# Values of four pairs of heads in one 512-column product per token chunk, the next batch's tokens two pairs before the batch ends

## The chip, the cores and the metric

The kernel runs on one core of a Trainium2 chip. The metric is the device time of one execution in microseconds (us); the median of several executions is compared. Engines: PE is TensorE (matmuls; its weight loads are shown as PEld), DVE is VectorE, ACT is ScalarE, POOL is GpSimd, SP is SyncE, which here issues nearly all plain transfers. The profile is one execution taken by the hardware profiler.

## What is computed

One transformer layer on 8 batches of 512 tokens with 128 features, in float32:

```python
x = x + attention(layernorm(x))       # 16 heads of 64, a relative position bias, softmax, output product
x = x + experts(layernorm(x))         # 16 experts of 512 hidden units, the best 4 of each token, softmax weights
```

The part that is changed is `v = split_heads(layernorm(x) @ Wv)`, with `Wv` of 128 by 1024, and the time at which the normalised tokens of the next batch become ready.

## The kernel before, in words

The 16 heads are worked as 8 pairs per batch, so attention has 64 steps, one for each pair (b, i) of batch b and pair i; step n = 8 b + i. After it come 79 blocks of 256 rows for the experts. Each engine has its own list of instructions, written out by hand in `step(b, i)` of that engine; engines meet through semaphores alone, and each engine works its list in order.

Products that need full precision are made of three matmuls (`three`, L1291): each operand is split into a high and a low part, and low x high, high x low and high x high are added up in PSUM. ACT makes a high part by a copy, DVE the low part by a subtraction.

A step of PE has this order (L1527 to L1577): `scores` of this pair (24 matmuls, four parts v of two heads); the transposes of parts 2 and 3 of the pair before (`weights_t`), with `project_out` of the pair before that between them; `project_v`, `project_q` and `project_k` for the next pair; `aside`, which in step 6 of a batch holds the four transposes of the next batch's tokens (`tokens_t`, L1284); `weigh_late` (L1387), the product of the values with parts 2 and 3 of the weights of the pair before; `aside_mid`; and `weigh_early` (L1399), the same with parts 0 and 1. Parts 0 and 1 take another way: DVE turns them in blocks (`turn_blocks`), SP writes them to DRAM (`pt_dram`) and reads them back transposed into `pt_d`; `weigh_early` of the next step waits for that read.

The values: `Wv` is worked in blocks of VW = 256 columns, which are two pairs. In each step `project_v` makes two of the four token chunks (128 tokens each) for one such block, 256 columns each, side by side in one PSUM bank (L1308). ACT copies that bank into `v_sb` (L880), which holds two blocks. So two pairs' values take two steps, and both are done a step before the first of the two pairs is weighed:

```python
for a in range(2):
    c = 2 * (i % 2) + a
    tok = slice(c * P, (c + 1) * P)
    mm = three(bank[:, a * VW:(a + 1) * VW], xnt_hi[:, tok], xnt_lo[:, tok],
               w_hi[2][:, cols], w_lo[2][:, cols])
```

In ACT's step (L935) the order is: the context copy, the exponentials of parts 0 and 1 with the copies of the turned weights between them, the exponential of part 2's first head, then the copy of the values, `queries_hi`, `keys_hi`, `tokens_hi` (in step 6), and the last three exponentials. In DVE's step (L1224): the score additions and minima, `turn_blocks` of parts 0, `early_extras` (in step 6 the four normalises of the next batch's tokens), part 3's scores, `extras` (in step 5 the last two stages of the routing of the batch before), `queries_lo`, `keys_lo`, `tokens_lo` (in step 6), `turn_blocks` of parts 1, and two reciprocals. POOL (L824) normalises the four parts by DVE's reciprocals and, from batch 1 on, issues the routing's 16 indirect scatters a batch between them (`SCATTER_AT`, L560: the first two behind parts 1 and 2 of step 5).

The transposed tokens `xnt_hi`, `xnt_lo` have one buffer. The next batch's are written in step 6, after the last products of this batch but before the first of the next, which are made in step 7.

At the start the weights are converted in two goes, the first 256 columns (`FIRST`) and the rest (`OTHERS`), in the order of L992 to L1010 on ACT and L1268 to L1277 on DVE.

Of the kernel before, what the change touches and what calls it, by code (L numbers as in the profile page):

```python
# [25 lines left out]
ALU = mybir.AluOpType  # L26
# [11 lines left out]
def layer_kernel(nc, x, wq, wk, wv, wo, rel_bias, onehot, ident, expert_no, before_tok, region, home_row, pad,  # L38
# [16 lines left out]
    VW = 2 * P  # L55
# [31 lines left out]
    with ExitStack() as ctx:  # L87
# [67 lines left out]
        xnt_hi = sb("xnt_hi", [P, S], F32R, attn)  # L155
        xnt_lo = sb("xnt_lo", [P, S], F32R, attn)
# [102 lines left out]
        FIRST, OTHERS = slice(0, VW), slice(VW, H * DH)  # L259
# [605 lines left out]
        def _(act):  # L865
            def tokens_hi(n):
                act.wait_ge(xt_rdy, n + 1)
                act.activation(xnt_hi[:], aside_bank[:], ACT.Copy).then_inc(xhi_rdy, 1)
# [124 lines left out]
            weights_hi(0, FIRST)  # L993
# [6 lines left out]
            weights_hi(1, FIRST)  # L1000
            tokens_hi(0)
            act.wait_ge(ld_w[2], 16)
            weights_hi(2, FIRST)
            act.wait_ge(far_cp, 1)
            act.activation(far_strips(0, 0, 2), far_bias(0, 0, 2), ACT.Copy).then_inc(far_rdy, 1)
            weights_hi(0, OTHERS)
            keys_hi(0, 0, ps_s[2])
            queries_hi(0, 0, ps_o)
            weights_hi(1, OTHERS)
            weights_hi(2, OTHERS)  # L1010
# [4 lines left out]
        def _(dve):  # L1015
            def tokens_lo(n):
                dve.wait_ge(xhi_rdy, n + 1)
                dve.tensor_tensor(xnt_lo[:], aside_bank[:], xnt_hi[:].bitcast(F32), ALU.subtract).then_inc(xlo_rdy, 1)
# [120 lines left out]
            def late_extras(b, i):  # L1139

                if (b, i) == (0, 0):
                    weights_lo(2, OTHERS, 6)
# [81 lines left out]
            def step(b, i):  # L1224
# [17 lines left out]
                if i == NPR - 2 and b < LAST:  # L1242
                    tokens_lo(b + 1)
# [24 lines left out]
            weights_lo(0, FIRST, 1)  # L1268
            dve.wait_ge(far_cp, 1)
            dve.tensor_copy(far_strips(1, 0, 2), far_bias(1, 0, 2)).then_inc(far_rdy, 1)  # L1270
            weights_lo(1, FIRST, 2)
# [11 lines left out]
        def _(pe):  # L1283
# [14 lines left out]
            def project_k(i, bank):  # L1298

                cols = slice(i * P, (i + 1) * P)  # L1300
                three(bank[:], w_hi[0][:, cols], w_lo[0][:, cols], xnt_hi[:], xnt_lo[:]).then_inc(k_rdy, 1)

            def project_q(i, bank):

                cols = slice(i * P, (i + 1) * P)
                three(bank[:], w_hi[1][:, cols], w_lo[1][:, cols], xnt_hi[:, ::-1], xnt_lo[:, ::-1]).then_inc(q_rdy, 1)

            def project_v(i, bank):  # L1308

                cols = slice(i // 2 * VW, (i // 2 + 1) * VW)  # L1310
                for a in range(2):
                    c = 2 * (i % 2) + a
                    tok = slice(c * P, (c + 1) * P)
                    mm = three(bank[:, a * VW:(a + 1) * VW], xnt_hi[:, tok], xnt_lo[:, tok],
                               w_hi[2][:, cols], w_lo[2][:, cols])
                mm.then_inc(v_rdy, 1)

            def scores(b, i, v):
# [12 lines left out]
                elif v == 2:  # L1331
                    if n:
                        pe.wait_ge(v_cp, n + 1)
# [53 lines left out]
            def weigh_late(b, i):  # L1387
# [3 lines left out]
                if n < NB * NPR - 1:  # L1391
                    pe.wait_ge(neg_rdy, TILES * (n + 1) + TILES - 1)
                for j in range(TC):
                    for hh in range(2):
                        col = (i % 2) * P + DH * hh
                        pe.matmul(ps_a[DH * hh:DH * hh + DH, 2 * P:4 * P], v_sb[:, i // 2 % 2, j, col:col + DH],  # L1396
                                  pt_e[:, hh, j, :], start=(j == 0), stop=(j == TC - 1))

            def weigh_early(b, i):  # L1399
# [9 lines left out]
                for j in range(TC):  # L1409
                    for hh in range(2):  # L1410
                        col = (i % 2) * P + DH * hh
                        mm = pe.matmul(ps_a[DH * hh:DH * hh + DH, 0:2 * P], v_sb[:, i // 2 % 2, j, col:col + DH],  # L1412
# [15 lines left out]
            def aside(b, i):  # L1428
# [4 lines left out]
                if i == NPR - 2 and b < LAST:  # L1433
# [16 lines left out]
            def aside_taken(b, i):  # L1450
# [10 lines left out]
                if i == NPR - 2 and b < LAST:  # L1461
# [65 lines left out]
            def step(b, i):  # L1527
# [7 lines left out]
                if n == 0:  # L1535
                    pe.wait_ge(w_lo_rdy, 3)
# [15 lines left out]
                if goes_on(up[0]):  # L1552
                    if up[0] > b:
                        pe.wait_ge(xlo_rdy, up[0] + 1)
                    pe.wait_ge(neg_rdy, TILES * n + 6)
                    project_v(up[1], values_bank)
                    if exists(one[0]):
                        pe.wait_ge(pt_cp, 4 * n - 3)
                    project_q(up[1], queries_bank)
                    if exists(one[0]):  # L1560
                        pe.wait_ge(pt_cp, 4 * n - 2)
                    project_k(up[1], keys_bank)
# [59 lines left out]
            project_k(0, ps_s[2])  # L1622
            pe.wait_ge(w_lo_rdy, 2)
            project_q(0, ps_o)
# [74 lines left out]
```

## Time and profile before

| what | us |
|---|---|
| median of three runs (lowest, highest) | 1087.23 (1084.98, 1088.99) |
| the profiled execution, its own time | 1086.4 |
| its span, first to last instruction | 1084.5 |
| PE busy in the span | 1054.4 |
| DVE, ACT, POOL busy | 854.2, 839.0, 698.5 |
| first step of attention starts at | 14.53 |
| last step of attention starts at | 766.74 |

Rows of a timeline give the start in us from the start of the span, the length, the engine, the line of the kernel, the operation, the tile written and those read, the shape, and a count where several instructions are merged; in square brackets stands how long the engine was idle before, and what ended it. Matmuls overlap in the pipeline, so their cost is read from the distance of two starts and not from their length. Times within a step are told from the start of its first score matmul.

### The profile page before, as it was taken

What the parts mean: (1) busy time and instruction counts of PE and PEld (TensorE: products, weight loads), DVE (VectorE), ACT (ScalarE), POOL (GpSimd) and SP (SyncE); (2) the same over time, 40 slices, a digit from 0 to 9 for tenths busy, and PEclk for the clock granted to TensorE, in tenths of its full rate; (3) what the DMA queues carried; (4) which work ended last, traced back from release to release, by engine and by line L of the source; (5) the groups of instructions that cost most, each with busy time, mean ns of one, the idle gap of its engine ahead of it and who ended that gap; (6) DMA issues with size and microseconds to landing.
All of it is one profiled execution on the core that took longest, in us unless ns stands there. A gap on an engine that the chain in (4) does not pass through costs nothing. (4 is left out here: it accounts for less than half of the span.)

```text
span 1084.5 us, 27654 instructions
## 1 busy us (share of the span) xinstructions
PE 1054.4 (97%) x8509; PEld 863.1 (80%) x8510; DVE 854.2 (79%) x2630; ACT 839.0 (77%) x2050; POOL 698.5 (64%) x914
## 2 busy tenths in 40 slices
PE   8999999999999999999999999999899999999994
PEld 4777777777777777777777777777699999999994
DVE  7878889889888988888898898888557655567774
ACT  5888888888888888887888888777767766677662
POOL 4654456775775677567657757665766777766663
PEclk9999999999999999999999999999999999999997
DMA  7676766776776677677767767787722523224552
GB/s 211 173 211 187 193 173 182 212 210 169 207 211 180 183 208 196 179 210 193 200 176 204 196 176 196 202 246 234 263 68 79 160 71 104 81 79 150 157 180 69
DMA packets 135346, 189.27 MB, mean 175 GB/s; under 512 B 19000, under 2 KB 108608, under 8 KB 135216
## 3 DMA queue, kind: packets, MB, share of 16 engines
q1 hardware_dynamic: 126064, 170.75, 56.7%
q0 software_dynamic: 9152, 16.94, 4.4%
q8 instruction: 63, 1.03, 0.4%
q14 instruction: 67, 0.55, 0.2%
HBM read 101.26 MB, written 88.31 MB: 175 GB/s over the span
## 5 line engine op out<-in xcount | busy, mean ns | idle before, releaser
L821 POOL TENSOR_SCALAR shared<-shared,rinv 128x512 f32<-128x512 f32 x512 | 350.1, 695 | 245.2 <-DVE rinv L1051 243.4
L889 ACT ACTIVATE shared<-shared,nmax 128x512 f32<-128x512 f32 x512 | 368.5, 733 | 73.9 <-DVE nmax L1045 73.9
L1045 DVE CUSTOM_DVE_ANT_0 shared<-bank,shared 128x512 f32<-128x512 f32 x512 | 330.2, 682 | 86.0 <-issue 32.8
L856 POOL DMA_INDIRECT y_dram<-yb,home x158 | 172.5, 1092 | 82.0 <-issue 57.2
L1067 DVE STREAM_TRANSPOSE turned<-shared 128x512 f32<-128x512 f32 x248 | 160.9, 687 | 0.0
L377 POOL DMA_INDIRECT xs_dram<-copies,slot x128 | 134.6, 1052 | 39.1 <-issue 25.5
L895 ACT ACTIVATE pt_e<-bank 128x512 f32<-128x512 f32 x256 | 144.6, 594 | 18.9 <-PE bank L1357 18.7
L1503 PE MATMUL bank<-shared,act_h 128*128 x1264 | 154.2, 275 | 2.1 <-DVE yb L1197 1.5
L1503 PEld LDWEIGHTS bank<-shared,act_h 128*128 128x128 f32 x1264 | 147.9, 192 | 2.9 <-issue 2.9
L1357 PE MATMUL bank<-idn,shared 128*128 128x128 f32 x1024 | 136.5, 276 | 0.5 <-DVE nmax L1045 0.5
L1357 PEld LDWEIGHTS bank<-idn,shared 128*128 128x128 f32 x1024 | 112.8, 141 | 23.5 <-issue 14.9
L1396 PE MATMUL bank<-pt_e,v_sb 128*64 128x256 f32 x1024 | 124.7, 385 | 2.0 <-DVE nmax L1045 1.5
L921 ACT ACTIVATE act_h<-bank,shared 128x256 f32<-128x256 f32 x316 | 123.9, 476 | 3.4 <-PE bank L1492 3.2
L1412 PE MATMUL bank<-pt_d,v_sb 128*64 128x256 f32 x1008 | 120.9, 381 | 5.1 <-DMA pt_d<-pt_dram 4.9
L1396 PEld LDWEIGHTS bank<-pt_e,v_sb 128*64 128x64 f32 x1024 | 70.9, 136 | 47.8 <-issue 22.0
L1343 PE MATMUL bank<-k_hi,q_lo 64*128 64x512 f32 x512 | 108.2, 419 | 0.8 <-DVE q_lo L1028 0.6
L889 ACT ACTIVATION_READ_ACCUMULATOR shared<-shared,nmax 128x1 f32 x512 | 106.8, 209 | 0.0
L1412 PEld LDWEIGHTS bank<-pt_d,v_sb 128*64 128x64 f32 x1008 | 73.5, 137 | 37.9 <-issue 7.6
L1197 DVE SCALAR_TENSOR_TENSOR yb<-bank,xb,part 128x128 f32<-128x128 f32 x158 | 48.2, 347 | 67.9 <-PE bank L1503 67.0
L1343 PE MATMUL bank<-k_hi,q_hi 64*128 64x512 f32 x512 | 100.6, 389 | 0.0
L1343 PE MATMUL bank<-k_lo,q_hi 64*128 64x512 f32 x512 | 100.5, 388 | 0.0
L1490 PE MATMUL bank<-xbt_hi,w_lo 128*128 128x256 f32 x316 | 96.0, 304 | 0.0
(165 smaller groups left out, 1915.2 us busy)
## 6 DMA issues: line engine op xcount, KB each, us to landing
pt_dram<-turned SPq DMA_DIRECT2D x496, 128.0 KB
pt_d<-pt_dram SPq DMA_DIRECT2D x124, 512.0 KB, 4.5
xb<-xs_dram SPq DMA_DIRECT2D x79, 130.0 KB, 2.1
shared<-in_experts SPq DMA_DIRECT2D x16, 514.0 KB
shared<-y_dram SPq DMA_DIRECT2D x32, 256.0 KB, 4.8
shared<-roll_dram SPq DMA_DIRECT2D x4, 768.0 KB, 9.1
y_dram<-yb,home POOLq DMA_INDIRECT x158, 2.4
xs_dram<-pad_sb SPq DMA_DIRECT2D x17, 130.0 KB, 4.0
```

The costliest lines, as they stand in the source:

```text
L377: pool.indirect_dma_start(xs_dram, bass.IndirectOffsetOnAxis(ap=slot[:, c * TOP + k:c * TOP + k + 1], axis=0), copies[:, c, k % 2, :], Non ...
L821: pool.tensor_scalar(tile, tile, rinv[:, 2 * v + hh:2 * v + hh + 1], 1.0, ALU.mult, ALU.mult)\
L856: pool.indirect_dma_start(y_dram, bass.IndirectOffsetOnAxis(ap=home[:, j, c:c + 1], axis=0), yb[:, j, c, :], None, bounds_check=last_row, ...
L889: act.activation(prob[:, v, hh, :], prob[:, v, hh, :], ACT.Exp, bias=nmax[:, n:n + 1], scale=-1.0, accum_out=rsum[:, n:n + 1]).then_inc(ex ...
L895: act.activation(pt_e[:, hh, :, (v - 2) * P:(v - 1) * P], weights_bank(b, i, v, hh)[:].rearrange("p (j q) -> p j q", j=TC), ACT.Copy)\
L1045: dve.tensor_tensor_reduce(prob[:, v, hh, :], score_bank(v, hh)[:], strips[:, 2 * i + hh, v * P:v * P + S], -1.0, BIG, ALU.add, ALU.min, n ...
L1067: dve.transpose(turned[:, v, :, :, hh, :].rearrange("p k j r -> p j k r"), prob[:, v, hh, :].rearrange("p (j k c) -> p j k c", k=TC, c=BK) ...
L1343: mm = pe.matmul(score_bank(v, hh)[:], q[rows, i % 2, v * P:(v + 1) * P], k[rows, i % 2, :], start=(m == 0), stop=(m == 2))
L1357: mm = pe.transpose(weights_bank(b, i, v, hh)[:, j * P:(j + 1) * P], prob[:, v, hh, j * P:(j + 1) * P], idn[:])
L1396: pe.matmul(ps_a[DH * hh:DH * hh + DH, 2 * P:4 * P], v_sb[:, i // 2 % 2, j, col:col + DH], pt_e[:, hh, j, :], start=(j == 0), stop=(j == T ...
L1412: mm = pe.matmul(ps_a[DH * hh:DH * hh + DH, 0:2 * P], v_sb[:, i // 2 % 2, j, col:col + DH], src[:, :, :, j, hh, :].rearrange("p v a r -> p ...
L1503: mm = pe.matmul(ps_y[:, c * D:(c + 1) * D], act_h[:, q % 2, f, c * P:(c + 1) * P], params[:, bass.ds(w + (W2 + f * D), D)], start=(f == 0 ...
```

## The change

A value product now has 512 columns, which are four pairs, for one token chunk; it takes one PSUM bank as before. Steps are counted in chunks: step n projects chunk m = n + 2, which is token chunk m mod 4 for the four pairs to which pair m mod 8 belongs, in batch m div 8. Step 0 projects chunks 0, 1 and 2, the last two steps none. `v_sb` holds two blocks of four chunks of 512 columns, so it doubles. `weigh_late` of pairs 0 and 4 waits until all four chunks of its block are copied; the last of the four is projected in the same step.

Because a batch's first chunk is now projected in step 6 of the batch before, the next batch's tokens are normalised, transposed and split in step 5 instead of step 6, and `xnt_hi`, `xnt_lo` have two buffers, by batch. At the start the first go of the conversion has 128 columns for keys and queries and 512 for values, and DVE does the low part of the values' first go after the first queries. The scratch for indirect transfers is set to 4096 bytes, where it had its default.

```diff
-    VW = 2 * P
+    VW = 4 * P
+    VP = VW // P
...
-        xnt_hi = sb("xnt_hi", [P, S], F32R, attn)
-        xnt_lo = sb("xnt_lo", [P, S], F32R, attn)
+        xnt_hi = sb("xnt_hi", [P, 2, S], F32R, attn)
+        xnt_lo = sb("xnt_lo", [P, 2, S], F32R, attn)
...
-        FIRST, OTHERS = slice(0, VW), slice(VW, H * DH)
+        FIRST, OTHERS = [slice(0, w) for w in (P, P, VW)], [slice(w, H * DH) for w in (P, P, VW)]
+
+        def chunk_of(b, i):
+
+            return b * NPR + i + 1
+
+        def chunk_exists(m):
+            return m < NB * NPR
...
-            def values(b, i, bank):
-
-                act.wait_ge(v_rdy, b * NPR + i + 1)
-                act.activation(v_sb[:, i // 2 % 2, 2 * (i % 2):2 * (i % 2) + 2, :].rearrange("p c d -> p (c d)"), bank[:],
-                               ACT.Copy).then_inc(v_cp, 1)
+            def values(m, bank):
+
+                act.wait_ge(v_rdy, m + 1)
+                act.activation(v_sb[:, m // TC % 2, m % TC, :], bank[:], ACT.Copy).then_inc(v_cp, 1)
...
                 if (b, i) == (0, 0):
-                    values(0, 0, banks[3])
+                    values(0, banks[3])
+                    values(1, banks[1])
...
                 exps(b, i, 2, 0)
+                if chunk_exists(chunk_of(*up)):
+                    values(chunk_of(*up), values_bank)
                 if goes_on(up[0]):
-                    values(*up, values_bank)
                     queries_hi(*up, queries_bank)
                     keys_hi(*up, keys_bank)
...
-                if i == NPR - 2 and b < LAST:
+                if i == NPR - 3 and b < LAST:
                     tokens_hi(b + 1)
...
-                if i == NPR - 2 and b < LAST:
+                if i == NPR - 3 and b < LAST:
                     normalise(dve, b + 1, 0, xn, rstd_rdy, xn_rdy)
...
             tokens_lo(0)
-            weights_lo(2, FIRST, 3)
-            weights_lo(0, OTHERS, 4)
+            weights_lo(0, OTHERS[0], 4)
             keys_lo(0, 0, ps_s[2])
             queries_lo(0, 0, ps_o)
-            weights_lo(1, OTHERS, 5)
+            weights_lo(2, FIRST[2], 3)
+            weights_lo(1, OTHERS[1], 5)
...
-            def project_v(i, bank):
-
-                cols = slice(i // 2 * VW, (i // 2 + 1) * VW)
-                for a in range(2):
-                    c = 2 * (i % 2) + a
-                    tok = slice(c * P, (c + 1) * P)
-                    mm = three(bank[:, a * VW:(a + 1) * VW], xnt_hi[:, tok], xnt_lo[:, tok],
-                               w_hi[2][:, cols], w_lo[2][:, cols])
-                mm.then_inc(v_rdy, 1)
+            def project_v(m, bank):
+
+                b, i = divmod(m, NPR)
+                cols, tok = slice(i // VP * VW, (i // VP + 1) * VW), slice(i % TC * P, (i % TC + 1) * P)
+                three(bank[:], xnt_hi[:, b % 2, tok], xnt_lo[:, b % 2, tok], w_hi[2][:, cols], w_lo[2][:, cols]).then_inc(v_rdy, 1)
...
                     if n:
-                        pe.wait_ge(v_cp, n + 1)
+                        pe.wait_ge(v_cp, min(n + 2, NB * NPR))
                         aside_taken(*before(b, i, 1))
...
                     pe.wait_ge(neg_rdy, TILES * (n + 1) + TILES - 1)
+                if i % VP == 0:
+                    pe.wait_ge(v_cp, n + VP)
...
-                if i == NPR - 2 and b < LAST:
+                if i == NPR - 3 and b < LAST:
                     pe.wait_ge(pt_cp, 4 * (b * NPR + i))
                     tokens_t(b + 1)
...
-                    project_v(0, banks[3])
+                    project_v(0, banks[3])
+                    project_v(1, banks[1])
...
                 if goes_on(up[0]):
-                    if up[0] > b:
-                        pe.wait_ge(xlo_rdy, up[0] + 1)
+                    m = chunk_of(*up)
+                    if m % NPR == 0 and chunk_exists(m):
+                        pe.wait_ge(xlo_rdy, m // NPR + 1)
                     pe.wait_ge(neg_rdy, TILES * n + 6)
-                    project_v(up[1], values_bank)
+                    if chunk_exists(m):
+                        project_v(m, values_bank)
+                    if n == 0:
+                        pe.wait_ge(v_cp, 2)
...
-    nc = bacc.Bacc("TRN2", target_bir_lowering=False, num_devices=1)
+    nc = bacc.Bacc("TRN2", target_bir_lowering=False, num_devices=1, dynamic_dma_scratch_size=4096)
```

## Rows read from the trace of the kernel before

**Rows 1.** The page, busy time, share of the span and instructions of each engine.

```profile
PE 1054.4 (97%) x8509; PEld 863.1 (80%) x8510; DVE 854.2 (79%) x2630; ACT 839.0 (77%) x2050; POOL 698.5 (64%) x914
```

**Rows 2.** Stretches: length, busy time of each engine, then granted clock, DMA share, GB/s.

```profile
107.00:767.00 660.00, 655.56 (x5218) 501.13 (x5218) 568.95 (x1798) 548.52 (x1341) 430.95 (x607) 1.00 0.71 198
```

**Rows 3.** Timeline of PE, step 1 of batch 3.

```profile
308.78 0.50 PE L1343 MATMUL bank<-k_hi,q_lo 64*128 64x512 f32 x2
...
314.59 0.28 PE L1295 MATMUL bank<-wv_lo,xnt_hi 128*128 128x256 f32 x1
...
315.19 0.40 PE L1294 MATMUL bank<-xnt_hi,wq_lo 128*128 128x512 f32 x1
...
316.36 0.40 PE L1296 MATMUL bank<-xnt_hi,wk_hi 128*128 128x512 f32 x1
316.68 1.95 PE L1396 MATMUL bank<-pt_e,v_sb 128*64 128x256 f32 x16
318.46 1.90 PE L1412 MATMUL bank<-pt_d,v_sb 128*64 128x256 f32 x16
320.29 0.50 PE L1343 MATMUL bank<-k_hi,q_lo 64*128 64x512 f32 x2
```

**Rows 4.** Timeline of ACT, the same step.

```profile
315.76 0.74 ACT L889 ACTIVATE shared<-shared,nmax 128x512 f32<-128x512 f32 x1
...
316.47 0.61 ACT L883 ACTIVATE v_sb<-bank 128x512 f32<-128x512 f32 x1
```

**Rows 5.** Timeline of PE, steps 6 and 7 of batch 3.

```profile
368.61 0.50 PE L1343 MATMUL bank<-k_hi,q_lo 64*128 64x512 f32 x2
...
376.51 0.63 PE L1288 MATMUL bank<-idn,xt 128*128 128x128 f32 x4
377.12 1.95 PE L1396 MATMUL bank<-pt_e,v_sb 128*64 128x256 f32 x16
...
380.72 0.50 PE L1343 MATMUL bank<-k_hi,q_lo 64*128 64x512 f32 x2
...
392.29 0.50 PE L1343 MATMUL bank<-k_hi,q_lo 64*128 64x512 f32 x2
```

**Rows 6.** Timeline of DVE, steps 5 and 6 of batch 3.

```profile
365.58 0.50 DVE L464 CAST slot<-slotf 128x16 int32<-128x16 f32 x1
365.99 0.69 DVE L1028 TENSOR_TENSOR q_lo<-bank,q_hi 128x512 fp32r<-128x512 f32 x1
...
375.28 1.08 DVE L397 TENSOR_SCALAR xt<-x_all,moments,rstd 128x128 f32<-128x128 f32 x4
...
378.75 0.69 DVE L1018 TENSOR_TENSOR xnt_lo<-bank,xnt_hi 128x512 fp32r<-128x512 f32 x1
```

**Rows 7.** Timeline of POOL, end of step 5 and start of step 6 of batch 3.

```profile
368.71 1.37 POOL L821 TENSOR_SCALAR shared<-shared,rinv 128x512 f32<-128x512 f32 x2 [0.72 <-DVE rinv L1051]
370.25 1.05 POOL L377 DMA_INDIRECT xs_dram<-copies,slot  x1 [0.17 <-issue]
```

**Rows 8.** The read-back: SP's issues in step 6, median landing, PE's waits in batch 7.

```profile
370.37 2.36 SPq L691 DMA_DIRECT2D pt_d<-pt_dram  x2
...
pt_d<-pt_dram SPq DMA_DIRECT2D x124, 512.0 KB, 4.5
...
703.73 1.95 PE L1412 MATMUL bank<-pt_d,v_sb 128*64 128x256 f32 x16 [1.27 <-DMA pt_d<-pt_dram]
...
753.34 1.95 PE L1412 MATMUL bank<-pt_d,v_sb 128*64 128x256 f32 x16 [0.34 <-DMA pt_d<-pt_dram]
```

**Rows 9.** Timeline of DVE, end of the start and step 0 of batch 0.

```profile
16.03 0.69 DVE L1045 CUSTOM_DVE_ANT_0 shared<-bank,shared 128x512 f32<-128x512 f32 x1 [0.65 <-DMA shared<-roll_dram]
...
25.56 0.94 DVE L1112 TENSOR_TENSOR wv_lo<-pt_e,wv_hi 128x768 fp32r<-128x768 f32 x1
```

**Rows 10.** The page, indirect transfers: group of POOL, then median us to landing.

```profile
L856 POOL DMA_INDIRECT y_dram<-yb,home x158 | 172.5, 1092 | 82.0 <-issue 57.2
...
y_dram<-yb,home POOLq DMA_INDIRECT x158, 2.4
```

More of the change, by code:

```diff
@@ L867, in tokens_hi @@
                 act.wait_ge(xt_rdy, n + 1)
-                act.activation(xnt_hi[:], aside_bank[:], ACT.Copy).then_inc(xhi_rdy, 1)
+                act.activation(xnt_hi[:, n % 2, :], aside_bank[:], ACT.Copy).then_inc(xhi_rdy, 1)
             def keys_hi(b, i, bank):
@@ L992, in _ @@
             act.wait_ge(ld_w[0], 16)
-            weights_hi(0, FIRST)
+            weights_hi(0, FIRST[0])
             for a in range(2):
@@ L999, in _ @@
             act.wait_ge(ld_w[1], 16)
-            weights_hi(1, FIRST)
+            weights_hi(1, FIRST[1])
             tokens_hi(0)
             act.wait_ge(ld_w[2], 16)
-            weights_hi(2, FIRST)
+            weights_hi(2, FIRST[2])
             act.wait_ge(far_cp, 1)
             act.activation(far_strips(0, 0, 2), far_bias(0, 0, 2), ACT.Copy).then_inc(far_rdy, 1)
-            weights_hi(0, OTHERS)
+            weights_hi(0, OTHERS[0])
             keys_hi(0, 0, ps_s[2])
             queries_hi(0, 0, ps_o)
-            weights_hi(1, OTHERS)
-            weights_hi(2, OTHERS)
+            weights_hi(1, OTHERS[1])
+            weights_hi(2, OTHERS[2])
             run_steps(step, drain)
@@ L1017, in tokens_lo @@
                 dve.wait_ge(xhi_rdy, n + 1)
-                dve.tensor_tensor(xnt_lo[:], aside_bank[:], xnt_hi[:].bitcast(F32), ALU.subtract).then_inc(xlo_rdy, 1)
+                dve.tensor_tensor(xnt_lo[:, n % 2, :], aside_bank[:], xnt_hi[:, n % 2, :].bitcast(F32), ALU.subtract).then_inc(xlo_rdy, 1)
             def keys_lo(b, i, bank):
@@ L1141, in late_extras @@
                 if (b, i) == (0, 0):
-                    weights_lo(2, OTHERS, 6)
+                    weights_lo(2, OTHERS[2], 6)
                 if (b, i) == (0, 1):
@@ L1296, in three, with project_k, project_q @@
                 return pe.matmul(to, a_hi, b_hi, start=False, stop=True)
-            def project_k(i, bank):
+            def project_k(b, i, bank):
                 cols = slice(i * P, (i + 1) * P)
-                three(bank[:], w_hi[0][:, cols], w_lo[0][:, cols], xnt_hi[:], xnt_lo[:]).then_inc(k_rdy, 1)
-            def project_q(i, bank):
+                three(bank[:], w_hi[0][:, cols], w_lo[0][:, cols], xnt_hi[:, b % 2], xnt_lo[:, b % 2]).then_inc(k_rdy, 1)
+            def project_q(b, i, bank):
                 cols = slice(i * P, (i + 1) * P)
-                three(bank[:], w_hi[1][:, cols], w_lo[1][:, cols], xnt_hi[:, ::-1], xnt_lo[:, ::-1]).then_inc(q_rdy, 1)
-            def project_v(i, bank):
-                cols = slice(i // 2 * VW, (i // 2 + 1) * VW)
-                for a in range(2):
-                    c = 2 * (i % 2) + a
-                    tok = slice(c * P, (c + 1) * P)
-                    mm = three(bank[:, a * VW:(a + 1) * VW], xnt_hi[:, tok], xnt_lo[:, tok],
-                               w_hi[2][:, cols], w_lo[2][:, cols])
-                mm.then_inc(v_rdy, 1)
+                three(bank[:], w_hi[1][:, cols], w_lo[1][:, cols], xnt_hi[:, b % 2, ::-1], xnt_lo[:, b % 2, ::-1]).then_inc(q_rdy, 1)
+            def project_v(m, bank):
+                b, i = divmod(m, NPR)
+                cols, tok = slice(i // VP * VW, (i // VP + 1) * VW), slice(i % TC * P, (i % TC + 1) * P)
+                three(bank[:], xnt_hi[:, b % 2, tok], xnt_lo[:, b % 2, tok], w_hi[2][:, cols], w_lo[2][:, cols]).then_inc(v_rdy, 1)
             def scores(b, i, v):
@@ L1392, in weigh_late @@
                     pe.wait_ge(neg_rdy, TILES * (n + 1) + TILES - 1)
+                if i % VP == 0:
+                    pe.wait_ge(v_cp, n + VP)
                 for j in range(TC):
                     for hh in range(2):
-                        col = (i % 2) * P + DH * hh
-                        pe.matmul(ps_a[DH * hh:DH * hh + DH, 2 * P:4 * P], v_sb[:, i // 2 % 2, j, col:col + DH],
+                        col = (i % VP) * P + DH * hh
+                        pe.matmul(ps_a[DH * hh:DH * hh + DH, 2 * P:4 * P], v_sb[:, i // VP % 2, j, col:col + DH],
                                   pt_e[:, hh, j, :], start=(j == 0), stop=(j == TC - 1))
@@ L1410, in weigh_early @@
                     for hh in range(2):
-                        col = (i % 2) * P + DH * hh
-                        mm = pe.matmul(ps_a[DH * hh:DH * hh + DH, 0:2 * P], v_sb[:, i // 2 % 2, j, col:col + DH],
+                        col = (i % VP) * P + DH * hh
+                        mm = pe.matmul(ps_a[DH * hh:DH * hh + DH, 0:2 * P], v_sb[:, i // VP % 2, j, col:col + DH],
                                        src[:, :, :, j, hh, :].rearrange("p v a r -> p (v a) r"),
@@ L1432, in aside @@
                     route_pe(pe, b - 1, ROUTE_PE[i])
-                if i == NPR - 2 and b < LAST:
+                if i == NPR - 3 and b < LAST:
                     pe.wait_ge(pt_cp, 4 * (b * NPR + i))
@@ L1460, in aside_taken @@
                         pe.wait_ge(carry_rdy, b)
-                if i == NPR - 2 and b < LAST:
+                if i == NPR - 3 and b < LAST:
                     pe.wait_ge(xlo_rdy, b + 2)
@@ L1535, in step @@
                 if n == 0:
-                    pe.wait_ge(w_lo_rdy, 3)
+                    pe.wait_ge(w_lo_rdy, 4)
                     pe.wait_ge(neg_rdy, TC)
                     project_v(0, banks[3])
+                    project_v(1, banks[1])
                     weights_first(0)
@@ L1621, in _ @@
             pe.wait_ge(w_lo_rdy, 1)
-            project_k(0, ps_s[2])
+            project_k(0, 0, ps_s[2])
             pe.wait_ge(w_lo_rdy, 2)
-            project_q(0, ps_o)
+            project_q(0, 0, ps_o)
             keep_busy(4)
```

8 lines of the change are left out of this document (4 added, 4 removed).

## The prediction

> **What bounds the kernel now.** I read the page's first part first: TensorE (PE) shows 97% busy and no other engine over 79%, PE's own weight loads apart [rows 1]. Busy time alone proves little for pipelined matmuls, so next come the stretches: between 107 and 767 us, the attention of batches 1 to 7, PE is busy in 655.6 of 660 us at a granted clock of 1.00 [rows 2]. Then one step of that stretch, on PE's timeline: batch 3, pair 1 starts its scores at 308.78 and the next step starts at 320.29, which is 11.51 us, and within it one group of matmuls starts where the one before ends [rows 3]. So in attention PE sets the pace, and whatever stops PE there is added to the end; work that leaves another engine is worth nothing unless PE waits for it. ACT's timeline of the same step shows where ACT stands beside PE [rows 4]. After that I read the step in which the next batch's tokens are turned [rows 5, 6, 7], the reads of the turned weights [rows 8], the start [rows 9] and the indirect transfers [rows 10].
>
> **The products themselves.** Before, a step issues six value matmuls of 256 columns: from the second (314.59) to the first query matmul (315.19) are five gaps in 0.60 us, 0.12 each. Query and key matmuls have 512 columns: 315.19 to 316.36 are five gaps in 1.17 us, 0.234 each [rows 3]. Six times 0.12 is 0.72, three times 0.234 is 0.70. The columns streamed are the same, and so is the time: 0 to 0.02 us a step, times 62 steps 0 to -1.2 us; I take **-0.6**. The Trainium skill says on its page "Perfetto Trace Analysis", section Matmuls, that larger matmuls are more efficient than smaller ones when possible. By that rule the three would keep the overhead of one small matmul each (0.12 less 256 columns at 2.4 GHz, 0.107, is 0.013, so 0.213 + 0.013 = 0.226, three 0.68), an estimate of 0.04 us a step or -2.5 us; the query and key rows show the overhead growing with the columns, and this trace so bears the rule out by a fraction only. Three weight loads a step also go; they run beside the matmuls. ACT's copy stays one of 512 columns a step.
>
> **The new wait.** A pair's values now come with four pairs at once, so all four token chunks must be in `v_sb` before the first pair of the four is weighed. The fourth chunk is projected in the very step whose `weigh_late` needs it, and the new wait on `v_cp` stands there for pairs 0 and 4 (in steps 1 and 5). In a plain step ACT's value copy starts at 316.47 and takes 0.61, so it ends at 317.08; `weigh_late` (L1396) starts on PE at 316.68 [rows 3, 4]. PE would have to wait at least 0.40 us. The copy cannot come earlier: ACT does it right after the exponentials of 315.76 to 316.50 [rows 4]. To that comes the way from ACT to PE, which no row shows for this pair; the nearest is DVE's last normalise, ended at 376.36, and PE's transpose of it at 376.51, 0.15 later [rows 5, 6]. So 0.40 to 0.6 per step, and I take 0.53. What is queued behind it on PE are `weigh_late`, `weigh_early` and the next step, and everything else follows PE, so all of it is lost.
>
> In step 5 of batches 0 to 6 the wait is covered: the four transposes of the next batch's tokens, which move there, stand ahead of `weigh_late`. The same pattern stands in step 6 today: transposes at 376.51, `weigh_late` at 377.12 [rows 5], 8.51 us into a step that starts at 368.61, while the copy ends 8.30 into a plain step. The slack is 0.21 against a signal of 0.15; without this cover it would cost 7 times 0.53 again. In batch 7 steps 1 and 5 have a later stop, where PE waits 1.27 and 0.34 us for the read-back weights [rows 8], and the loss goes into those. That leaves step 1 of batches 0 to 6: 7 x 0.53 = **+3.7** (2.8 to 4.2; with the two of batch 7 uncovered 5.0).
>
> **The tokens one step earlier.** PE's four transposes take 377.12 - 376.51 = 0.61 us wherever they stand, so step 5 grows and step 6 shrinks by that. But step 5 already has DVE's routing work, which ends with the cast at 365.58 + 0.50 and leaves no room before `q_lo` at 365.99 [rows 6]. The four normalises (1.08 from the first start to the last end, so about 1.0 of DVE's time) push this back, and `tokens_lo` (0.69, the next starting a little before its end) adds 0.6 before the weights are turned [rows 6]. DVE's step then ends 1.6 us later while PE's step is only 0.6 longer: the turn of the second half and the last reciprocals come 1.0 later, seen from the next step. Two things are late next. First POOL: it normalises the third and fourth part of pair 5 behind those reciprocals with a scatter of 1.05 between (today from 368.71, the scatter at 370.25, the fourth part after it, [rows 7]); one us later the fourth part ends about where PE wants to transpose it, 0 to 0.3 late, I take 0.1. Second the read-back of the turned weights: the issue of the second read ends at 370.37 + 2.36 = 372.7; a median 4.5 later makes 377.2, and one us more 378.2, where PE's `weigh_early` in step 6 would come at 368.61 + 9.7 = 378.3 [rows 3, 8]. That is even, so I let two of six batches stop there for 0.4: 0 to 0.6 a batch, I take 0.15. For batches 1 to 6 (batch 0 has no routing in step 5) this is 6 x 0.25 = **+1.5** (0 to 5). On the other side step 7 now takes 392.29 - 380.72 = 11.57 [rows 5] because step 6 was late, against 11.51 for a plain step: 7 x 0.06, at best 0.1, **-0.5**. The wait of step 7 on the tokens moves to step 6 with them; the tokens are ready by the end of step 5, so it is never the last. SP issues nothing new; POOL issues the same scatters in the same places.
>
> **Start and end.** At the start DVE converts 2560 columns of weights before its first scores instead of 2304 (128, 128, 896, 512, 896 against 256, 256, 256, 768, 768). At 0.94 us for 768 columns [rows 9] 256 more cost 0.3; today DVE waits 0.65 there for the strips [rows 9], but the order also delays the first queries a little. In step 0 PE does three chunks instead of two, 0.70 more, ahead of transposes for which DVE waits; DVE later saves 0.3 on the shorter rest of the value weights. Together 0 to 1.2, I take **+0.5**. Step 6 of batch 7 has no value product any more, which frees 0.70 on PE, but `weigh_early` behind it waits for a read that lands within half a us of its present place: 0 to -0.7, I take **-0.3**.
>
> **The small scratch.** A scratch of 4096 bytes pays for the second token buffer and the larger `v_sb`. The scatters land 2.4 us after their issue [rows 10] and each takes POOL 1.09, so only two or three are open at once; no row shows a transfer that waits for room: 0 at best, and rival (4) at worst.
>
> **Sum.** -0.6 + 3.7 + 1.5 - 0.5 + 0.5 - 0.3 = +4.3 us. The profiled execution took 1086.4 us (span 1084.5 and 1.9 around it), 0.8 under the median of the three runs, 1087.23. The difference goes on the median: **1091.5 us**.
>
> **Rivals.** (1) *The wait is hidden*: if ACT reached its copy 0.5 us earlier in steps 1 than the rows show, the +3.7 falls away and the sum is +0.6, 1087.8. Against it: copy and `weigh_late` stand 0.4 apart the wrong way in a step that PE packs. (2) *Step 5 overflows* (slower): if POOL's fourth part is normalised after PE's turn, or the read-back lands later than assumed, each of six batches pays up to 1.0 for the turn and 1.0 for the scatter that stands between instead of 0.25. It decides as soon as the second read lands over 9.7 us into step 6. At 1.8 a batch this is 6 x 1.55 = +9.3, so 1100.8. For it: no spare time on DVE in step 5 [rows 6]; against it: the read comes out even with `weigh_early`, not behind it [rows 3, 8]. (3) *Faster*: wait hidden, nothing late in step 6, the whole gain of the larger product and of the last step: -1.2 - 0.7 - 0.7 = -2.6, 1084.6; to be faster by more than 0.5% it would need a product faster than any row shows. (4) *The ring is short*: if every scatter had to await the landing of the one before, 158 of them would need 2.4 us each, 379, where they now fill 172.5 + 82.0 us with their waits [rows 10]: +125, 1212. The Trainium skill speaks for its possibility: "DMA: Bandwidth & Descriptors", section Terms, has software-made descriptors of 16 bytes kept in rings in a piece of SBUF, by which 4 KB holds 256 of them on each of its partitions, an estimate. No run here shows such a ring full.
>
> **Chances.** Forecast 0.64, (1) 0.10, (2) 0.16, (3) 0.08, (4) 0.02. A change of 0.5% is 5.4 us, about what a measurement of this kernel can tell from no change. Faster: something over half of (3), 0.05. Slower: the fifth of the forecast in which several terms stand at their upper ends (0.13), nearly all of (2) and (4): 0.30. The rest, 0.65, is within 0.5%. With every term of the forecast at its low end (-1.2, 2.8, 0, -0.7, 0, -0.7) the sum is +0.2; the range goes on to 1086, past rival (1) and half the way to (3). Upward it takes 5.0 for the wait, 1.2 at the start and half of the overflow: 4.3 + 1.3 + 0.7 + 4.6 = +10.9, 1098. It leaves out about 0.08 below and 0.11 above.
>
> **What the next profile must show.** Value rows of 512 columns, 192 of them, 0.234 apart; in step 1 of each batch an idle stretch of about 0.5 us before L1396, ended by ACT's value copy, and none in step 5; step 1 at 12.0 us, step 5 at 12.1, step 6 at 11.5 to 11.9, step 7 at 11.5; indirect transfers as long as before. If steps 1 stay at 11.5, or steps 6 pass 12.5, the prediction is wrong in its main term.

## The result and the profile after the change

The changed kernel takes 1090.99 us (median of 11 runs, 1087.97 to 1095.48) where the kernel before, run beside it, takes 1086.87 (11 runs): 4.1 us more, a ratio of 1.0038 with a 95% interval of 1.0022 to 1.0053, which is 2.4 to 5.8 us. The forecast was +4.3, to 1091.5. The profiled execution took 1088.26 us (span 1086.4 and 1.9 around it), one of the shortest of its kernel, so the total is read from the runs and the profile is read for where time goes.

First the page's first part, and its larger group of indirect transfers (POOL).

```profile
PE 1052.3 (97%) x8317; PEld 854.3 (79%) x8318; DVE 855.1 (79%) x2630; ACT 838.9 (77%) x2050; POOL 698.4 (64%) x914
...
L864 POOL DMA_INDIRECT y_dram<-yb,home x158 | 171.7, 1087 | 82.3 <-issue 58.2
```

PE's busy share is that of [rows 1], with 192 instructions fewer (64 products of three matmuls instead of six). The indirect transfers are as long as in [rows 10].

Next the view of waits, two of PE's rows of the attention part: engine, the line that waits, releaser, then us in total, times and the longest.

```profile
PE bank L1403 <- ACT v_sb L891: 4.3, 9, 0.5
PE bank L1419 <- DMA pt_d<-pt_dram: 2.9, 4, 1.4
```

The first row is new: nine stops before the late weighing (L1403 now), ended by ACT's value copy (L891). Nine is seven steps 1 of batches 0 to 6 and steps 1 and 5 of batch 7. Now PE's timeline in step 1 of batch 3, which answers to [rows 3].

```profile
310.63 0.50 PE L1348 MATMUL bank<-k_hi,q_lo 64*128 64x512 f32 x2
...
316.55 0.40 PE L1304 MATMUL bank<-wv_lo,xnt_hi 128*128 128x512 f32 x1
316.78 0.39 PE L1305 MATMUL bank<-wv_hi,xnt_hi 128*128 128x512 f32 x1
...
319.07 1.95 PE L1403 MATMUL bank<-pt_e,v_sb 128*64 128x256 f32 x16 [0.48 <-ACT v_sb L891]
320.81 1.93 PE L1419 MATMUL bank<-pt_d,v_sb 128*64 128x256 f32 x16
322.67 0.49 PE L1348 MATMUL bank<-k_hi,q_lo 64*128 64x512 f32 x2
```

And ACT's timeline of the same step, which answers to [rows 4].

```profile
318.31 0.61 ACT L891 ACTIVATE v_sb<-bank 128x512 f32<-128x512 f32 x1
```

The step takes 322.67 - 310.63 = 12.04 us against 11.51 before. The copy ends at 318.92 and the late weighing starts at 319.07: the signal from ACT to PE takes 0.15. The prediction had the same 0.15 from a pair of rows that does not show it: PE started its last key product at 376.19 and went on to the transposes at 376.51 without a stop [rows 5], so it did not wait there for DVE's normalise, and the agreement is luck. The value matmuls follow each other by 0.23, as long as two of 256 columns did. Last, PE's timeline of steps 5, 6 and 7 of the same batch (each begins with an L1348 row), answering to [rows 5].

```profile
359.49 0.51 PE L1348 MATMUL bank<-k_hi,q_lo 64*128 64x512 f32 x2
...
367.42 0.63 PE L1297 MATMUL bank<-idn,xt 128*128 128x128 f32 x4
367.98 1.95 PE L1403 MATMUL bank<-pt_e,v_sb 128*64 128x256 f32 x16
...
371.59 0.50 PE L1348 MATMUL bank<-k_hi,q_lo 64*128 64x512 f32 x2
...
377.26 0.47 PE L1303 MATMUL bank<-wv_hi,xnt_lo 128*128 128x512 f32 x1
...
381.32 1.95 PE L1419 MATMUL bank<-pt_d,v_sb 128*64 128x256 f32 x16
383.19 0.50 PE L1348 MATMUL bank<-k_hi,q_lo 64*128 64x512 f32 x2
...
394.69 0.50 PE L1348 MATMUL bank<-k_hi,q_lo 64*128 64x512 f32 x2
```

Step 5 is 12.10, without a stop in it, step 6 is 11.60, step 7 is 11.50: together 35.20, against a plain 11.51 and the 12.11 and 11.57 of [rows 5], 35.19. The tokens' transposes (L1297) do cover the copy in step 5, but barely, as ACT's timeline of that step shows:

```profile
367.21 0.61 ACT L891 ACTIVATE v_sb<-bank 128x512 f32<-128x512 f32 x1
```

The copy ends at 367.82, and 0.15 later, at 367.97, the late weighing is free to start; PE reaches it at 367.98.

### The profile page after: what moved, and what is told of

Read it like the earlier page. It is cut to its first block and busy times, and to the rows that moved or that the text cites. A ratio compares the mean times of both kernels' runs of the same rounds, so it can differ in the third digit from the quotient of the medians.

```text
span 1086.4 us, 27271 instructions
## 1 busy us (share of the span) xinstructions
PE 1052.3 (97%) x8317; PEld 854.3 (79%) x8318; DVE 855.1 (79%) x2630; ACT 838.9 (77%) x2050; POOL 698.4 (64%) x914
## 5 line engine op out<-in xcount | busy, mean ns | idle before, releaser
L1403 PE MATMUL bank<-pt_e,v_sb 128*64 128x256 f32 x1024 | 124.6, 385 | 6.8 <-ACT v_sb L891 4.3
L1403 PEld LDWEIGHTS bank<-pt_e,v_sb 128*64 128x64 f32 x1024 | 72.1, 136 | 51.9 <-issue 26.3
L1348 PE MATMUL bank<-k_hi,q_lo 64*128 64x512 f32 x512 | 108.2, 418 | 1.2 <-DVE q_lo L1037 1.2
L1348 PE MATMUL bank<-k_lo,q_hi 64*128 64x512 f32 x512 | 100.6, 388 | 0.0
L1348 PE MATMUL bank<-k_hi,q_hi 64*128 64x512 f32 x512 | 100.6, 388 | 0.0
```

Source lines behind the costliest of these rows:

```text
L1348: mm = pe.matmul(score_bank(v, hh)[:], q[rows, i % 2, v * P:(v + 1) * P], k[rows, i % 2, :], start=(m == 0), stop=(m == 2))
```

## The experiments

The theory: the wait on the value copy in steps 1 is the loss, and the moved tokens, the start, the larger product and the scratch are worth next to nothing. The rival: the loss lies in one of those.

**ACT copies the values earlier.** This takes the lateness away and leaves the wait.

```diff
+                awaited = exists(one[0]) and one[1] % VP == 0
+                if awaited and chunk_exists(chunk_of(*up)):
+                    values(chunk_of(*up), values_bank)
                 exps(b, i, 2, 0)
-                if chunk_exists(chunk_of(*up)):
+                if not awaited and chunk_exists(chunk_of(*up)):
                     values(chunk_of(*up), values_bank)
```

> The changed kernel, but in steps 1 and 5 of a batch (those whose late weighing waits for the fourth chunk) ACT copies the values ahead of the exponentials of the third query tile's first head instead of behind them; nothing else moves. Theory (the wait on the copy is the main loss): the stretch of about 0.53 us before the late weighing of step 1, ended by ACT's copy, is gone, step 1 comes back from 12.04 to about 11.50, seven times, so 3.2 to 3.8 us less than the changed kernel: 1087.2 to 1087.8 on its median of 1091.0, and level with the kernel before within 0.15%. The exponentials come 0.6 later in those steps; by the theory that is behind what PE waits for. Rival (the loss lies in the tokens' earlier step, the start or the scratch): the time stays at 1090.5 to 1091.5, with the wait gone from the profile and its 0.5 us turned up as a stall elsewhere in the same step.

Measured: 1086.31 us (12 runs), 0.9999 of the kernel before (0.9984 to 1.0014), and 4.6 under the changed kernel on the same chip (next experiment). ACT's and then PE's timeline, step 1 of batch 3:

```profile
315.79 0.61 ACT L891 ACTIVATE v_sb<-bank 128x512 f32<-128x512 f32 x1
```

```profile
308.81 0.50 PE L1351 MATMUL bank<-k_hi,q_lo 64*128 64x512 f32 x2
...
316.70 1.95 PE L1406 MATMUL bank<-pt_e,v_sb 128*64 128x256 f32 x16
...
320.31 0.50 PE L1351 MATMUL bank<-k_hi,q_lo 64*128 64x512 f32 x2
```

The copy now ends at 316.40, before PE is ready; the stop is gone and the step is 11.50. No wait of L1406 on the copy is left in the view of waits. So the wait carries the whole loss within the interval; the rival, which kept the time at 1090.5 or more, falls. The gain is 0.8 us over the theory's upper end, less than the two intervals leave open (each 1.6 us or more to either side); the theory counted seven stops, and batch 7, below, has an eighth that counts.

**The changed kernel again**, unaltered.

> The changed kernel unaltered, as the base for its neighbours on the same chip. Theory: 1.002 to 1.0055 times the kernel before, steps 1 of batches 1 to 5 again 12.04 +- 0.02 (a fixed cost), and the stop of 1 us before the early weighing of batch 0, step 5, which the first profile shows, does not come again in the same place (a late transfer of that one execution). Rival: that stop comes again with the same size, and is then a fixed part of the change's cost.

Measured: 1090.90 us (12 runs), 1.0043 of the kernel before (1.0025 to 1.0061). Its waits:

```profile
PE bank L1403 <- ACT v_sb L891: 4.3, 9, 0.5
PE bank L1419 <- DMA pt_d<-pt_dram: 2.1, 3, 1.6
```

The nine stops come again to the tenth; those on the read-back change in number and size. The stop in step 5 of batch 0 (0.81 us) did not come again, so it is no fixed part of the change's cost; the kernel before with a scratch of 1024 bytes (below) has one of 0.82 in the same place.

**The wait in every step.**

```diff
-                if i % VP == 0:
-                    pe.wait_ge(v_cp, n + VP)
+                pe.wait_ge(v_cp, min(n + VP, NB * NPR))
```

> The changed kernel, but the late weighing of every step waits for the value copy of its own step, not only that of steps 1 and 5: the suspected wait, multiplied. Theory (the copy ends 0.4 after PE is ready, the signal takes 0.15): each step in which nothing stands between the products and the late weighing pays about 0.53, that is five more steps of eight (0, 2, 4, 6, 7; in 3 routing work and in 5 the tokens' transposes cover it), in eight batches about 38 steps, less what is absorbed by later stops in batch 7 and in steps that already wait for the read-back: 16 to 21 us over the changed kernel, 1107 to 1112. Rival (the wait is hidden behind the read-back and only moves a stop): under 3 us over the changed kernel.

Measured: 1105.86 us (4 runs), 15.0 over the changed kernel, just under the expected range and far from the rival. In the view of waits and PE's timeline (step 4 of batch 3):

```profile
PE bank L1402 <- ACT v_sb L891: 22.2, 47, 0.5
```

```profile
366.10 1.95 PE L1402 MATMUL bank<-pt_e,v_sb 128*64 128x256 f32 x16 [0.47 <-ACT v_sb L891]
368.20 1.95 PE L1418 MATMUL bank<-pt_d,v_sb 128*64 128x256 f32 x16
```

There are 47 - 9 = 38 more stops, as counted, and 22.2 - 4.3 = 17.9 us of them. By the medians about 3 us of these come back. Step 4 shows one way: its early weighing follows the late one by 368.20 - 366.10 = 2.10 where in step 1 of the changed kernel it follows by 320.81 - 319.07 = 1.74 and in its step 4 by 357.62 - 355.32 = 2.30, so 0.2 of the stop goes into what held it there. Fewer stops on the read-back may be another: this profile has 1.3 us of them, the changed kernel's second profile 2.1.

**Six products of 256 columns**, all else as in the changed kernel.

```diff
-                three(bank[:], xnt_hi[:, b % 2, tok], xnt_lo[:, b % 2, tok], w_hi[2][:, cols], w_lo[2][:, cols]).then_inc(v_rdy, 1)
+                for h in range(2):
+                    half = slice(cols.start + h * 2 * P, cols.start + (h + 1) * 2 * P)
+                    mm = three(bank[:, h * 2 * P:(h + 1) * 2 * P], xnt_hi[:, b % 2, tok], xnt_lo[:, b % 2, tok],
+                               w_hi[2][:, half], w_lo[2][:, half])
+                mm.then_inc(v_rdy, 1)
```

> The changed kernel, but a token chunk's values are computed by six matmuls of 256 columns instead of three of 512; the weights' order, the wait and the tokens' place stay. It measures the larger product by itself. Theory (the time goes with the columns): 0 to +1.2 us over the changed kernel, a ratio to it of 1.000 to 1.001, six value rows 0.118 apart against three 0.232 apart. Rival (larger matmuls are worth more than their columns): 2.5 us or more over the changed kernel.

Measured: 1089.95 us (12 runs), 1.0033 of the kernel before (1.0020 to 1.0046) beside 1.0043 for the changed kernel: no loss can be told, and the rival's 2.5 us more (1093.4) lies above that interval's end, 1.0046 x 1086.17 = 1091.2. The median lies 0.95 under the changed kernel's, on the other side of the theory's 0 to +1.2, which the intervals do not tell apart from it. PE's timeline, step 1 of batch 3:

```profile
316.01 0.28 PE L1304 MATMUL bank<-wv_lo,xnt_hi 128*128 128x256 f32 x1
...
316.60 0.40 PE L1303 MATMUL bank<-xnt_hi,wq_lo 128*128 128x512 f32 x1
```

From the second value matmul to the query are five gaps in 0.59, 0.118 each; half a product costs half its time. Plain steps tell a little more than the medians: steps 0 and 2 of batches 1 to 6 take 11.51 and 11.52 us on the mean in the two profiles of the kernel before, 11.50 and 11.49 in the two of the changed kernel, and 11.51 here. So the larger product does save 0.01 to 0.02 us a step.

**The kernel before again.** No edit.

> The kernel before unaltered, for a second profile of it: which of the stops on the read-back weights in its batches 4 to 7 come again. Theory (they come from transfers that collide, not from the engines): the fixed parts of its steps come again within 0.02 us (step 1 11.50, step 5 11.51, step 6 12.11, step 7 11.58), while the steps that the first profile shows long (batch 4 step 7 12.67, batch 5 step 7 12.38, batch 7 step 1 13.24, batch 7 step 5 12.09) change by some tenths. Rival: they come again with the same lengths; then the shorter steps 1 and 7 of the changed kernel's batches 4 to 7 are part of what the change does.

Measured: 1086.44 us, one run. Its waits on the read-back, then two of those stops in PE's timeline (batch 1 step 7, batch 7 step 1):

```profile
PE bank L1412 <- DMA pt_d<-pt_dram: 4.5, 6, 1.4
```

```profile
200.96 1.95 PE L1412 MATMUL bank<-pt_d,v_sb 128*64 128x256 f32 x16 [0.60 <-DMA pt_d<-pt_dram]
...
704.07 1.95 PE L1412 MATMUL bank<-pt_d,v_sb 128*64 128x256 f32 x16 [1.13 <-DMA pt_d<-pt_dram]
```

Of the four long steps two came again: step 1 of batch 7 (its stop 1.13 us after 1.27 in [rows 8]) and step 7 of batch 5 (12.38 us after 12.39). Step 7 of batch 4 and step 5 of batch 7 did not, and others stand where the first profile had none. So the stops come and go, but less freely than the theory has it. Its step 5, fixed within 0.02 us, was missed too: 11.51 to 11.55 in batches 1 to 6. Those that came again are not fixed either: with the scratch of 1024 bytes (below), step 1 of batch 7 is 11.90 and step 7 of batch 5 is 11.61. The rival is not excluded; the section on the prediction comes back to it.

**The tokens one step earlier, alone**, in the kernel before.

```diff
-        xnt_hi = sb("xnt_hi", [P, S], F32R, attn)
-        xnt_lo = sb("xnt_lo", [P, S], F32R, attn)
+        xnt_hi = sb("xnt_hi", [P, 2, S], F32R, attn)
+        xnt_lo = sb("xnt_lo", [P, 2, S], F32R, attn)
...
-                if i == NPR - 2 and b < LAST:
+                if i == NPR - 3 and b < LAST:
...
-    nc = bacc.Bacc("TRN2", target_bir_lowering=False, num_devices=1)
+    nc = bacc.Bacc("TRN2", target_bir_lowering=False, num_devices=1, dynamic_dma_scratch_size=4096)
```

> The kernel before with one part of the change alone: the next batch's tokens turned in step 5 into a second buffer (and the small scratch that makes room for it); the value products stay six of 256 columns for two pairs, and no new wait stands before the late weighing. Theory (the wait on the copy is the loss, the move costs almost nothing): step 5 12.1, step 6 11.6, step 7 11.5, together 35.15 against 35.2 before, and a time within 1.5 us of the kernel before. My prediction's terms for this part (1.5 lost in step 6, 0.5 gained in step 7) give +1.0. Rival (the move is the loss): +3 us or more, with stops on the read-back weights or on POOL's normalise in step 6.

Measured: 1087.34 us (12 runs), 1.0005 of the kernel before (0.9985 to 1.0025). The rival's +3 us lies just outside, the theory and the prediction's +1.0 inside. PE's timeline, batch 3, steps 5, 6 and 7:

```profile
359.98 0.50 PE L1343 MATMUL bank<-k_hi,q_lo 64*128 64x512 f32 x2
...
372.12 0.50 PE L1343 MATMUL bank<-k_hi,q_lo 64*128 64x512 f32 x2
...
377.70 0.39 PE L1294 MATMUL bank<-wv_hi,xnt_lo 128*128 128x256 f32 x1
...
383.63 0.50 PE L1343 MATMUL bank<-k_hi,q_lo 64*128 64x512 f32 x2
...
389.31 0.36 PE L1294 MATMUL bank<-wv_hi,xnt_lo 128*128 128x256 f32 x1
...
395.20 0.50 PE L1343 MATMUL bank<-k_hi,q_lo 64*128 64x512 f32 x2
```

12.14, 11.51 and 11.57: in this batch step 6 is a plain step although DVE and POOL are late in it, and step 7 keeps its 11.57 although nothing before it is late. In step 6 the first value matmul stands 5.58 into the step, in step 7 5.68. In the changed kernel, whose first value product on new tokens stands in step 6, that 0.1 is there: 377.26 - 371.59 = 5.67.

Step 6 is not plain in every batch. Its early weighing waits for the read-back in two of the batches 1 to 6, 0.87 us in batch 1 and 0.25 in batch 4, where the two profiles of the kernel before have no such stop in a step 6 of these batches. Batch 1:

```profile
191.41 1.95 PE L1412 MATMUL bank<-pt_d,v_sb 128*64 128x256 f32 x16 [0.87 <-DMA pt_d<-pt_dram]
```

So part of what the rival named is there; it is about 1.1 us in this execution, not 3.

**A scratch of 1024 bytes**, in the kernel before (`dynamic_dma_scratch_size=1024`, no other edit).

> The kernel before with another part of the change alone, and stronger: a scratch for indirect transfers of 1024 bytes, a quarter of the changed kernel's. Theory (two or three transfers are open at once and never wait for room): the indirect transfers take 1.06 and 1.09 us of POOL as before, and the time stays within 0.3%. Rival (the ring becomes short): POOL's indirect transfers get longer, to the 2.4 us of a landing, and the blocks of the second half, where POOL waits for them, get longer with them: over 1% in all.

Measured: 1087.11 us (10 runs), 1.0008 of the kernel before (0.9987 to 1.0028). The page's groups:

```profile
L856 POOL DMA_INDIRECT y_dram<-yb,home x158 | 172.8, 1094 | 80.8 <-issue 55.6
...
L377 POOL DMA_INDIRECT xs_dram<-copies,slot x128 | 135.1, 1055 | 39.4 <-issue 25.9
```

Neither POOL's time nor the landing (a median of 2.5 us) changes at a quarter of the changed kernel's scratch. The rival falls.

**Values first, and the experts' loads four steps earlier.** On top of the first experiment:

```diff
-                for _ in range(2 if b == LAST else 1 if 1 <= b < 6 and i == 6 else 0):
+                for _ in range(2 if b == LAST else 1 if 1 <= b < 6 and i == 2 else 0):
```

> The changed kernel with ACT's values first in steps 1 and 5, and with the loads of the experts' weights in batches 1 to 5 issued in step 2 instead of step 6, so that they run beside the read-back that step 3 uses, whose early weighing comes 1.7 us later in its step (11.37) than a plain step's (9.67). Theory: the stops of 0.4 to 1.2 us that single profiles show in step 7 of batches 4 and 5 go, and nothing takes their place: 0.5 to 2 us under the version with the values first alone, 1084.3 to 1086 where the kernel before is 1086.2. Rival (those stops do not come from the experts' loads): level with the version with the values first within 0.5 us, the stops still there.

Measured: 1085.65 us (12 runs, 1083.39 to 1093.03), 1.0011 of the kernel before (0.9991 to 1.0031). Its one stop on the read-back (the version with the values first alone has two, 1.9 us in all):

```profile
PE bank L1422 <- DMA pt_d<-pt_dram: 1.7, 1, 1.7
```

That one stands in the last step; those of step 7 of batches 4 and 5 are gone, but the changed kernel's second profile has none there either. Inconclusive: the interval holds both answers, and one profile each of stops that come and go decides nothing. No version here beats the kernel before by what can be measured; putting the values first brings the changed kernel back to it.

## Why the prediction was right, and where its steps were not

**The new wait** was the main term, and it is: 0.53 was said for a step, 12.04 - 11.50 = 0.54 is measured, by the copy's end and a signal of 0.15 as worked out. Step 5 of batches 0 to 6 is covered as said (no stop in the timeline; and with the values first step 5 of batch 3 is 12.06, against 12.05 to 12.10 in batches 1 to 6 of the changed kernel).

What failed in it is the sentence that in batch 7 "the loss goes into" the later stops on the read-back. PE's timeline of the changed kernel, batch 7, steps 1, 5 and 6:

```profile
704.10 1.95 PE L1403 MATMUL bank<-pt_e,v_sb 128*64 128x256 f32 x16 [0.48 <-ACT v_sb L891]
706.18 1.95 PE L1419 MATMUL bank<-pt_d,v_sb 128*64 128x256 f32 x16
...
753.66 1.95 PE L1403 MATMUL bank<-pt_e,v_sb 128*64 128x256 f32 x16 [0.49 <-ACT v_sb L891]
...
764.93 1.95 PE L1403 MATMUL bank<-pt_e,v_sb 128*64 128x256 f32 x16 [0.41 <-DVE nmax L1054]
```

And with the values first, step 6 of batch 7:

```profile
759.77 1.95 PE L1406 MATMUL bank<-pt_e,v_sb 128*64 128x256 f32 x16 [0.95 <-DVE nmax L1057]
```

The same step in the kernel before (second profile):

```profile
762.84 1.95 PE L1396 MATMUL bank<-pt_e,v_sb 128*64 128x256 f32 x16 [0.22 <-DVE nmax L1045]
```

In step 1 no stop on the read-back follows, so these 0.54 are paid in full (12.44 us against 11.89 with the values first). The 0.54 of step 5 is swallowed, but one step later and by another wait: without it the late weighing of step 6 waits for DVE's score maxima 0.95 instead of 0.41, which is 0.54 more. The last line explains that room: step 6 has no value product any more, and the 0.70 that this frees on PE goes into the wait for DVE's maxima, 0.22 before and 0.95 with the values first. The term is thus 8 x 0.54 = +4.3 instead of +3.7, inside the bounds given (2.8 to 5.0), and nearer to the 4.6 that taking the wait's cause away gives back.

**The larger product**: -0.6 was said, between 0 and -1.2; the gaps are 0.118 and 0.23, and the plain steps are shorter by the 0.01 to 0.02 us that these gaps give, which the medians cannot tell from nothing. The Trainium skill's rule that larger matmuls are more efficient ("Perfetto Trace Analysis", section Matmuls) shows no more than this gain here. It is well under the 0.04 a step that the prediction had estimated by it.

**The tokens one step earlier** were put at +1.5 and -0.5. DVE's lateness came as worked out, and what is late next with it, by the timelines of DVE, POOL and SP in step 6 of batch 3 (from 371.59):

```profile
371.22 1.29 DVE L1076 STREAM_TRANSPOSE turned<-shared 128x512 f32<-128x512 f32 x2
```

```profile
372.74 1.36 POOL L829 TENSOR_SCALAR shared<-shared,rinv 128x512 f32<-128x512 f32 x2 [1.31 <-DVE rinv L1060]
```

```profile
374.39 2.39 SPq L699 DMA_DIRECT2D pt_d<-pt_dram  x2
```

DVE turns until 372.51, POOL's normalise starts 1.15 into the step against 0.10 before [rows 7], and the read's issue ends at 376.78, 5.19 into the step against 4.1 [rows 5, 8]: each some 1.1 later. But PE's early weighing at 381.32 follows the late one without a stop: what was "even" came out just in time. The mis-sized terms are 0.1 for POOL (the step with the tokens alone is 11.51, so 0) and, in size, 0.15 a batch for the read. The stop that this term names does come, as said in few batches: 0.87 and 0.25 us in two of six with the tokens alone, but only 0.17 and 0.20 us, in batch 6 alone, in the two profiles of the changed kernel. Step 7's 0.06 was explained wrongly, "because step 6 was late": by the tokens-only run it belongs to the first value product on new tokens. In the changed kernel that product stands in step 6, so the gain of step 7 is handed to step 6, and without a stop on the read-back all three steps together cost 0. Why that product starts 0.1 later was not tried.

**Start and last step**: put at +0.5 and -0.3. The profile puts the start of step 1 at 24.38 us, but the start differs by more than that between executions of one kernel (below), so the part ahead of the first scores is not told apart. From the first scores to step 2 of batch 0 the two profiles of the kernel before take 22.17 and 22.58 us, those of the changed kernel 22.84 and 22.61; 0.54 of these are the wait of step 1, so the third chunk of step 0 leaves no cost that can be seen. The -0.3 for step 6 of batch 7 is 0: what is freed there waits for DVE's maxima, as shown above, and not for the read. **The scratch**: 0 was right, with room to spare.

**Fewer stops on the read-back** have no term in the prediction. Every profile has one of 1.1 to 1.7 us in the last step of attention. Without it, the four profiles with values made for two pairs (the kernel before twice, the tokens alone, the small scratch) have five stops each, 2.0 to 4.0 us in all; the six with values made for four pairs have three at most, 0 to 1.5 us. Why is not shown. It is also not shown that the median executions have the same: the profiled execution of the changed kernel is 2.7 and 1.8 us under its median, those of the kernel before are within 1 us of theirs. If they have, the change gives back some 2 us there, and something of that size which no profile names must stand against it.

Together: 4.3 for the wait, against 3.7. The rest is about 0, against +0.6; it is shown only as a sum, by the run with the values first, at 0.9999 of the kernel before (-1.7 to +1.5 us). The mechanism of the main term was right. That the whole came within 0.2 us is luck: the measured interval is 2.4 to 5.8, and several small terms were wrong in opposite directions. Rivals (1) and (3) fall with the stops seen, (2) with steps 6 of 11.6 to 12.0, (4) with the scratch of 1024.

## What to carry to other kernels

Gathering work into one larger product moves the last part of its operand closer to its first use; compare the end of that part's copy plus the engine-to-engine signal with the time at which the consumer is ready, in each step, before counting what the larger product saves. The repair is the order on the copying engine, not the product: one copy placed ahead of one activation gave the 4.6 us back. Of two stops that were to absorb a loss here, on the read-back in batch 7, neither did, while a wait for DVE's maxima that comes again in both profiles of the changed kernel (0.41 and 0.40 us) did; a stop seen in one profile is no cover to count on.

## What the runs showed of the hardware

The start was not expected to differ by more than 3 us between executions of one kernel. PE's timeline of the kernel before (second profile) and then of the changed kernel (second profile), four small matmuls and the first scores:

```profile
4.64 1.89 PE L1610 MATMUL bank<-shared,rb_sb 32*16 32x512 f32 x4
...
13.32 0.51 PE L1343 MATMUL bank<-k_hi,q_lo 64*128 64x512 f32 x2 [1.09 <-DVE q_lo L1028]
```

```profile
4.70 3.59 PE L1622 MATMUL bank<-shared,rb_sb 32*16 32x512 f32 x4
...
16.99 0.51 PE L1348 MATMUL bank<-k_hi,q_lo 64*128 64x512 f32 x2 [0.62 <-DVE q_lo L1037]
```

The same four matmuls take 1.89 or 3.59 us, and the first scores follow 3.7 later. It is not the change: its own first profile has the first scores at 13.81, and the kernel before with the scratch of 1024 bytes has four matmuls of 3.59 and its first scores at 16.95. The stretches from 4 to 8 us, in the same order (window, its length, PE busy and matmuls, granted clock, DMA share, GB/s):

```profile
4.00:8.00 4.00, 4.00 (x17) 1.00 0.93 352
```

```profile
4.00:8.00 4.00, 4.00 (x6) 1.00 0.96 341
```

Both rows give a granted clock of 1.00, the upper level of 2.4 GHz, and PE busy throughout, and before them PE does the same eight matmuls in both kernels; yet its matmuls run at about half the pace in one. What sets it stays open. A smaller part goes with the clock: in the first profile of the kernel before, whose first scores stand at 14.53, the granted clock is 0.57 between 8 and 12 us, where the second, at 13.32, has 1.00. The two profiles of the changed kernel so differ by 16.99 - 13.81 = 3.2 us before the loop begins, which is nearly the size of the effect studied: totals of single profiles are not compared here, only steps.
